# Combining a pair of head quads from the pv bank, with three ScalarE operations on GpSimd and new slots for the interleaved jobs

**Profiler page.** How to read it: one execution, slowest core, us unless ns; L and a number is a source line. 1 busy time by engine, 2 the same in 40 slices (tenths; PEclk the granted TensorE clock), 3 DMA queues, 4 the chain that set the end, 5 groups by cost and what they waited for, 6 DMA issues and landing times.

```text
span 569.5 us, 13271 instructions
## 1 busy us (share of the span) xinstructions
PE 529.5 (93%) x4229; PEld 334.3 (59%) x4229; DVE 442.7 (78%) x805; ACT 383.8 (67%) x707; POOL 277.4 (49%) x314
## 2 busy tenths in 40 slices
PE   8899999999999889997999979999799989899997
PEld 6564556665666565664666656566466656354556
DVE  4888886898788986899778997789968887776114
ACT  6347778777876658775676747767487777667732
POOL 3946434576247814566335743367234782107211
PEclk9989999999999989999999989999899999898999
DMA  6773064615355243523446133470425424340201
GB/s 205 203 242 95 3 150 114 231 33 135 101 156 174 59 131 76 224 74 75 111 113 232 28 94 93 114 258 2 120 70 141 157 59 131 79 168 0 88 9 37
DMA packets 34367, 65.29 MB, mean 115 GB/s; under 512 B 9810, under 2 KB 11930, under 8 KB 32282
## 3 DMA queue, kind: packets, MB, share of 16 engines
q1 hardware_dynamic: 34330, 64.81, 38.7%
HBM read 34.65 MB, written 4.44 MB: 69 GB/s over the span
## 4 chain that ended last, share of the span: by engine, by line
PE 67%; DVE 12%; POOL 9%; issue 6%; ACT 2%; DMA 1%; SPq 0%; DVEq 0%; POOLq 0%; ACTq 0%
PE pv L560 16%; PE st L546 13%; PE misc L673 9%; PE nat L529 8%; PE misc L645 7%; DVE neg_max L1037 7%; PE misc L632 7%; POOL b_part L1334 3%; POOL b_part L1329 3%; POOL y L1322 2%; DVE y L1103 2%; ACT probs L861 2%; DVE stats L1048 2%; PE misc L609 1%; PE nat L585 1%
## 5 line engine op out<-in xcount | busy, mean ns | idle before, releaser
L1037 DVE TENSOR_REDUCE neg_max<-nat 128x1 f32<-128x512 f32 x512 | 328.4, 679 | 64.1 <-PE nat L529 62.2
L861 ACT ACTIVATE probs<-st 128x512 f32<-128x512 f32 x505 | 289.9, 598 | 123.7 <-PE st L546 111.5
L529 PE MATMUL nat<-ks,qs 63*128 63x512 f32 x512 | 241.3, 495 | 13.0 <-DVE neg_max L1037 10.4
L546 PE MATMUL st<-qs,ks 64*128 64x512 f32 x505 | 233.2, 489 | 4.6 <-ACT probs L861 3.9
L546 PEld LDWEIGHTS st<-qs,ks 64*128 64x128 f32 x505 | 92.1, 189 | 78.6 <-ACT probs L861 54.4
L560 PE MATMUL pv<-probs,vs 128*32 128x512 f32 x1024 | 126.0, 610 | 0.0
L529 PEld LDWEIGHTS nat<-ks,qs 63*128 63x128 f32 x512 | 94.2, 188 | 29.4 <-DVE neg_max L1037 22.6
L673 PE MATMUL misc<-w_in 64*128 64x256 f32 x512 | 75.6, 387 | 0.0
L1305 POOL TENSOR_TENSOR attnT<-pair_ctx,inv_sum 128x512 f32<-128x512 f32 x15 | 19.3, 1285 | 113.1 <-DMA inv_sum<-inv_dram 113.1
L560 PEld LDWEIGHTS pv<-probs,vs 128*32 128x32 f32 x1024 | 27.0, 110 | 55.8 <-issue 44.4
L673 PEld LDWEIGHTS misc<-w_in 64*128 64x128 f32 x512 | 54.4, 195 | 6.3 <-issue 0.8
(11 more groups left out here) (152 smaller groups left out, 695.7 us busy)
## 6 DMA issues: line engine op xcount, KB each, us to landing
ks<-hi SPq DMA_DIRECT2D x64, 128.0 KB, 2.6
qs<-hi SPq DMA_DIRECT2D x64, 128.0 KB, 2.5
w_in<-w SPq DMA_DIRECT2D x8, 1024.0 KB
w_in<-w2T SPq DMA_DIRECT2D x8, 1024.0 KB
ctx_in<-ctxT SPq DMA_DIRECT2D x8, 512.0 KB, 3.8
ks<-lo SPq DMA_DIRECT2D x32, 128.0 KB, 2.6
qs<-lo SPq DMA_DIRECT2D x32, 128.0 KB, 2.5
y<-x SPq DMA_DIRECT2D x8, 512.0 KB, 3.5
```

The lines of the kernel that those rows point to most:

```text
L529: mm(ring(at)[:, :], qs[rows, 2 * g + jj, c * P:(c + 1) * P], ks[rows, 2 * g + jj, :], start=True, stop=True).then_inc(nat_done, 1)
L546: mm(st_of(u, prep)[:, :], ks[rows, 2 * g + jj, kc * P:(kc + 1) * P], qs[rows, 2 * g + jj, :], start=True, stop=True).then_inc(st_done, 1)
L861: act.activation(probs[kc % 4][:, j, :], st_of(u, prep)[:, :], ACT.Exp).then_inc(exp_done, 1)
L1037: dve.tensor_reduce(neg_max[:, g % 2, col:col + 1], ring(at_nat(n))[:, :], AX.X, ALU.max, negate=True).then_inc(max_done, 1)
```

**Starting point.**

| | before |
|---|---|
| median of 3 runs | 575.1 us (575.05 to 575.94) |
| the profiled execution | 571.25 us, span 569.5 us |
| mean granted clock of TensorE | 0.979 |
| TensorE (PE) busy | 529.5 us (93%) |
| VectorE (DVE) busy | 442.7 us (78%) |
| ScalarE (ACT) busy | 383.8 us (67%) |
| GpSimd (POOL) busy | 277.4 us (49%) |

**Reference program.**

```python
def layernorm(x): return (x - x.mean(-1)) / sqrt(x.var(-1) + 1e-5)

def xattn(q, ctx):                      # q, ctx: (8, 512, 256)
    qh = heads(q @ Wq.T + bq) / 4       # 16 heads of 16
    kh = heads(ctx @ Wk.T + bk)
    vh = heads(ctx @ Wv.T + bv)
    return unheads(softmax(qh @ kh.T) @ vh) @ Wo.T + bo

def ffn(x):                             # item g has W1[g] (1024x256), W2[g] (256x1024)
    h1 = einsum('gmh,goh->gmo', x, W1) + b1[:, None]
    return einsum('gmo,gho->gmh', h1, W2) + b2[:, None]

x = x + xattn(layernorm(x), ctx)
out = x + ffn(layernorm(x))
```

**Modification.**

- The VectorE operation that combines a pair reads the odd quad from the pv bank in PSUM and no longer from its copy `odd_sum` in SBUF. The copy is still made, for the sums. The next pair's first `pv` now waits for the combine (`odd_out`) where it waited for the copy (`odd_copied`).
- The masks of the even quad (`mask_even`) and the rounded half of the context (`ctx_split`) are computed by GpSimd where ScalarE did it, with other waits; `even_quad` waits for the mask before it.
- The jobs have new slots, and the transfers and GpSimd's work have a new order within a turn.
- In the part ahead of the turns (cut below) the first transposed maxima are taken one `nat` earlier, with their own bank.

```diff
@@ -66,25 +66,24 @@
 RING = UNITS + QUADS
 TURN_AFTER = 2
 
-XT_AT = (0, 1)
-K_AT = (3, 4, 4, 4, 5, 5, 6, 7, 7, 8, 8, 9)
-Q_AT = (12, 12, 12, 13, 13, 13, 15, 15, 15, 16, 16, 17)
-WO_AT = (19, 20, 21, 21, 22, 23, 24, 24)
-V_AT = (28, 28, 29, 29, 30, 31, 32, 32)
-YT_AT = (34, 34)
-Z_AT = (36, 36, 36, 37, 38, 39, 40, 41)
-W21_AT = (44, 45, 47, 48, 52, 52, 53, 55, 55, 57, 57, 59, 60, 61, 61, 62, 62, 62)
-
-EVEN_AT = (24, 50)
-MASK_AT = (29, 58)
-ODD_AT = (35, 2)
-PAIR_AT = (39, 9)
-INVERT_AT = (59, 7)
-Y_NORM_AT = (32, 32)
-CTX_AT = 40
-X_STATS_AT = (33, 35)
-X_AGGREGATE_AT = 50
-X_NORM_AT = (57, 61)
+XT_AT = (0, 0)
+K_AT = (3, 3, 4, 4, 5, 5, 7, 7, 7, 8, 8, 8)
+Q_AT = (11, 12, 12, 13, 13, 14, 15, 15, 16, 16, 17, 17)
+WO_AT = (19, 19, 21, 21, 22, 23, 24, 24)
+V_AT = (28, 28, 28, 29, 30, 31, 32, 32)
+YT_AT = (35, 35)
+Z_AT = (37, 37, 38, 38, 40, 40, 41, 41)
+W21_AT = (44, 45, 46, 47, 48, 49, 51, 52, 53, 54, 55, 56, 57, 58, 59, 60, 61, 62)
+
+EVEN_AT = (18, 50)
+MASK_AT = (19, 51)
+ODD_AT = (36, 2)
+PAIR_AT = (37, 3)
+INVERT_AT = (48, 7)
+Y_NORM_AT = (32, 33)
+X_STATS_AT = (46, 50)
+X_AGGREGATE_AT = 52
+X_NORM_AT = (58, 58)
 
 LAST_ST = 42
 LAST_WO_BANKS = (5, 6)
...
@@ -422,38 +421,35 @@
                     return
                 if post:
                     stack_quad(b, 3)
-                if load:
-                    wait_apart(sp, ctx_ready, b + 1)
-                    load_ctx(b + 2)
-                if post:
                     gather_sums(b - 1, 1)
                     save_inverse(b - 1, 1)
                 store_max(b, 1)
                 if post:
                     spread_inverse(b - 1, 1)
+                    wait_apart(sp, w21_done, 2 * b)
+                    wait_apart(sp, b2_part_ready, b)
+                    load_ffn(b)
+                store_max(b, 2)
+                if prep:
+                    stack_quad(b + 1, 0)
+                    stack_quad(b + 1, 1)
+                store_max(b, 3, prep)
+                gather_sums(b, 0)
                 if load:
                     wait_apart(sp, norm_ready[0], 4 * (b + 2))
                     load_x(b + 2)
-                if post:
-                    wait_apart(sp, w21_done, 2 * b)
-                    wait_apart(sp, b2_part_ready, b)
-                    load_ffn(b)
                 if prep:
-                    stack_quad(b + 1, 0)
-                store_max(b, 2)
-                gather_sums(b, 0)
-                store_max(b, 3, prep)
-                if prep:
-                    stack_quad(b + 1, 1)
+                    stack_quad(b + 1, 2)
                 if post:
                     store_out(b - 1, 0)
                     store_out(b - 1, 1)
-                if prep:
-                    stack_quad(b + 1, 2)
+                if load:
+                    wait_apart(sp, ctx_ready, b + 1)
+                    load_ctx(b + 2)
                 load_y(b)
+                save_inverse(b, 0)
                 if prep:
                     store_max(b + 1, 0)
-                save_inverse(b, 0)
                 spread_inverse(b, 0)
 
...
@@ -554,7 +550,7 @@
                     if g % 2:
                         wait(pe, even_out, pair + 1)
                     else:
-                        wait(pe, odd_copied, pair)
+                        wait(pe, odd_out, pair)
                 wait(pe, exp_done, UNITS * b + 4 * n + 4)
                 for j in range(4):
                     last = mm(pv_bank[32 * j:32 * j + 32, :], vs[:, kc, 4 * g + j, :],
...
@@ -891,14 +888,8 @@
                 n = 2 * b + pair
                 wait(act, pv_done, 16 * b + 8 * pair + 4)
                 wait(act, sums_in, 32 * n)
+                wait(act, even_masked, n)
                 act.activation(even_sum[:, :], pv_bank[:, :], ACT.Copy).then_inc(even_out, 1)
-
-            def mask_even(b, pair):
-                n = 2 * b + pair
-                wait(act, even_out, n + 1)
-                wait(act, odd_out, n)
-                act.activation(even_ctx[:, :], even_sum[:, :], ACT.Copy,
-                               scale=half_lo[:, 0:1]).then_inc(even_masked, 1)
 
             def odd_quad(b, pair):
                 n = 2 * b + pair
@@ -947,9 +938,8 @@
                     for pair in range(2):
                         if u == EVEN_AT[pair]:
                             even_quad(b, pair)
-                        if u == MASK_AT[pair]:
-                            mask_even(b, pair)
                     if not prep and u == MASK_AT[1] + 1:
+                        wait(act, even_out, 2 * b + 2)
                         wait(act, sums_in, 32 * (2 * b + 1))
                         wait(act, odd_out, 2 * b + 1)
                         act.activation(odd_sum[:, :], even_sum[:, :], ACT.Copy,
@@ -964,8 +954,6 @@
                         odd_quad(b, 0)
                     if post and u == YT_AT[-1]:
                         yT_copy(b - 1, 0, 0)
-                    if load and u == CTX_AT:
-                        ctx_split(b + 2)
                     if load and u == X_NORM_AT[0]:
                         wait(act, yT_done, 2 * b if post else 0)
                         wait(act, xT_done, 2 * (b + 2))
...
@@ -1088,7 +1076,7 @@
                 wait(dve, odd_copied, n + 1)
                 wait(dve, even_masked, n + 1)
                 wait(dve, attn_ready, n)
-                dve.scalar_tensor_tensor(pair_ctx[:, :], odd_sum[:, :], half_hi[:, 0:1], even_ctx[:, :],
+                dve.scalar_tensor_tensor(pair_ctx[:, :], pv_bank[:, :], half_hi[:, 0:1], even_ctx[:, :],
                                          ALU.mult, ALU.add).then_inc(odd_out, 1)
 
             def invert(b, pair):
...
@@ -1297,12 +1286,25 @@
                                  v_nat[:, :, 64 * g:64 * g + 64].rearrange("p c (h d) -> p c h d", h=4))\
                     .then_inc(v_stacked, 1)
 
+            def mask_even(b, pair):
+                n = 2 * b + pair
+                wait(pool, even_out, n + 1)
+                wait_apart(pool, odd_out, n)
+                pool.tensor_scalar(even_ctx[:, :], even_sum[:, :], half_lo[:, 0:1], None,
+                                   ALU.mult).then_inc(even_masked, 1)
+
             def divide(b, pair):
                 n = 2 * b + pair
                 wait(pool, inv_ready, 16 * n + 16)
                 wait(pool, odd_out, n + 1)
                 wait(pool, wo_done, 2 * b)
                 pool.tensor_tensor(attnT[:, pair, :], pair_ctx[:, :], inv_sum[:, :], ALU.mult).then_inc(attn_ready, 1)
+
+            def ctx_split(b):
+                wait_apart(pool, ctx_loaded, 16 * (b + 1))
+                wait_apart(pool, v_done, 2 * b)
+                wait_apart(pool, qk_done, 4 * b)
+                pool.tensor_copy(ctx_hi[:, :, :], ctx_in[:, :, :]).then_inc(ctx_hi_ready, 1)
 
             def ctx_rest(b):
                 wait(pool, ctx_hi_ready, b)
@@ -1341,9 +1343,11 @@
                 if not prep:
                     v_stack(b, 3)
                     divide(b - 1, 1)
+                    mask_even(b, 0)
                     inverse_root(1, b - 1)
                     b2_parts(b)
                     add_b2(b - 1)
+                    mask_even(b, 1)
                     divide(b, 0)
                     add_bo(b)
                     return
@@ -1351,25 +1355,31 @@
                     xT_split(b + 1)
                 if post:
                     v_stack(b, 3)
+                if prep:
+                    qk_split(b + 1, 1)
+                if post:
                     divide(b - 1, 1)
                 if prep:
-                    qk_split(b + 1, 1)
                     qk_split(b + 1, 0)
+                mask_even(b, 0)
                 if post:
                     inverse_root(1, b - 1)
                 b2_parts(b)
                 if post:
                     add_b2(b - 1)
                 if load:
-                    ctx_rest(b + 2)
                     inverse_root(0, b + 2)
-                add_bo(b)
                 if prep:
                     v_stack(b + 1, 0)
                     v_stack(b + 1, 1)
+                if load:
+                    ctx_split(b + 2)
+                    ctx_rest(b + 2)
                 divide(b, 0)
                 if prep:
                     v_stack(b + 1, 2)
+                mask_even(b, 1)
+                add_bo(b)
 
             pool.memset(ident[:, :], 0.0).then_inc(pool_set, 1)
             pool.memset(neg_half[:, :], -0.5).then_inc(pool_set, 1)
```

More of the change, by code:

```diff
@@ L364, in stack_quad, with store_max @@
                                      src[rows, which, g // 2, :].bitcast(F32)).then_inc(stacked[g], 16)
-            def store_max(b, g, prep=True):
-                wait_apart(sp, max_done, RING * (b + g // 3) + at_maxT(g, prep) + 1)
+            def store_max(b, g, prep=True, at=None):
+                wait_apart(sp, max_done, RING * (b + g // 3) + (at_maxT(g, prep) if at is None else at) + 1)
                 wait_apart(sp, st_done, UNITS * (b - 1) + 16 * g + 16)
@@ L495, in _ @@
             load_ctx(1)
```

(24 more changed lines are left out.)

**Outcome.** New time over old: 0.9546, so faster.

The changed kernel takes 548.88 us (median of 4 runs, 547.03 to 550.25) against 575.08 us: a ratio of 0.9546, 95% interval 0.9508 to 0.9583, or 26.2 us less.

What follows compares the result with a forecast made beforehand. TensorE was taken to bound the steady turns, its cadence breaking once a turn. Removing 1.93 + 1.49 + 1.4 = 4.8 us in four turns gave 575.1 - 19.2 = 555.9 us, forecast 556 us, range 549 to 565.

Steps and rivals of the forecast that it cites:

- The main cause: Mid-turn combine of pair 0, both large inputs in SBUF: 4.87 us beside GpSimd in four of seven turns, median 826 ns.
- ScalarE's relief: Two masks and the context's rounding go to GpSimd, off the path that sets the end; GpSimd's queue gets longer.
- VectorE's delay reaches TensorE: Score banks undrained during the slow combine: 1.93 and 1.49 us idle, 1.4 us clock loss; 4.8 us in four turns.
- PSUM as input keeps the combine out of GpSimd's way: Combine with its large input from PSUM: about 0.75 us expected beside a busy GpSimd, so waits and dip go.
- The pv job's new wait costs nothing: Next pv job waits for the combine, not ScalarE's copy; combine in slot 37, pv in slot 42, no cost expected.
- the new slots and moves: New slots within a turn may give back or cost a microsecond or two; put at zero.
- Slower side: GpSimd delivers a mask late, VectorE waits, 2 us more in each of seven turns, about 589 us; slower given 0.05.

**Why the prediction had the cause right and the size wrong.**

**The main cause.** A batch item is one turn of 64 slots, into which all jobs are placed. The combine of a pair of head quads, a VectorE instruction with two large inputs in SBUF, was held up by GpSimd in four turns and took 4.87 us. With the old SBUF operands left as they were, and that combine moved from slot 39 to slot 43, where GpSimd is idle, it took 0.74 us and the kernel fell from 575.5 to 554.0 us. That is 21.5 us, over four fifths of the 26.2 us that the whole change gives. ScalarE's relief, the new order of transfers and the PSUM operand are not needed for it.

**VectorE's delay reaches TensorE: right.** VectorE drains the score banks in order, so a blocked combine stopped the bank ring. The prediction priced this at 1.93 us of idle TensorE before a score product, 1.49 us before the matmuls that wait for VectorE's output sum, and 1.4 us of lowered clock: 4.8 us in each of four turns, 19.2 us in all, taken off 575.1 us. With only the combine moved out of GpSimd's way, three of the four long turns went from 68.2 or 68.3 us to 63.5 us, which is 4.75 us, and the fourth to 64.5 us. The items in the sum were each off a little: in the changed kernel 0.8 to 0.9 us of the 1.49 us stays, as VectorE's output sum waits for GpSimd's add, and the lowered clock cost about 1.5 us where 1.4 us had been read, since half speed had begun just before TensorE went on at 201.82. The slow combine that the prediction shows ends at 198.58 by its own row (193.71 + 4.87), 0.55 us behind GpSimd's last instruction and not 0.47 us, which changes no item.

**PSUM as input keeps the combine out of GpSimd's way: right.** Fifteen combines took 0.74 to 0.75 us, also inside a busy stretch of GpSimd. The Trainium skill's page SBUF — State Buffer, section Who interferes with whom, says that a VectorE instruction with two SBUF inputs contends with a GpSimd instruction that reads SBUF, and one with at most one SBUF input, outside certain modes, does not. The trace agrees: 4.87 us with two SBUF inputs beside GpSimd's adds, 0.74 us with one of them in PSUM.

**The pv job's new wait costs nothing: right for the changed slots, and half the story.** The pv job is the product of the probabilities with the values, which writes the PSUM bank that the combine now reads. The prediction looked at pair 0 alone (combine in slot 37, pv in slot 42) and did not name pair 1, whose combine the change moves from slot 9 to slot 3 while the pv job stands in slot 10. The PSUM input alone, in the old slots, took 564.4 us: pv waited 1.1 to 1.8 us a turn for the combine of pair 1. With that combine moved to slot 6 as well, the kernel took 557.0 us. A part of what the new slots are worth is that they make the PSUM operand free.

**The step that failed: the new slots and moves were put at zero.** In place of nothing the runs show about 5 us for them in the time. Removing the blocking alone, by the later slot, gave 21.5 us where the sum had 19.2 us, and the changed kernel, at 548.9 us, is 5.1 us below that kernel's 554.0 us; these 2.3 and 5.1 us make up the miss of 7 us. In the six middle turns of the traces this difference is 4.7 us. A second comparison, on one chip, has the PSUM input in both kernels: 557.0 us with the old slots and only the combine of pair 1 moved to slot 6, against 549.1 us. Of these 7.9 us the middle turns hold 2.3 us, and 4 us lie behind them, at a granted clock of 0.90 against 0.96. A long turn falls from about 63.5 us to 62.8 or 62.9 us in most cases, and the two short turns from 61.4 us in the kernel before to 60.9 and 60.7 us. Of the 5.3 us by which the mean long turn got shorter, the three items above make up about 4.1 us (1.93 + 0.65 + 1.5, an estimate), and the rest lies elsewhere in the turn. Which of the new slots, the order of transfers, the order of GpSimd's work or the moved rounding gives it was not taken apart.

**The operand and the slots are two ways out of the same blocking.** With the SBUF operand put back into the changed kernel, that is with the new slots and moves alone, the kernel took 554.2 us, and its combines 1.21 us at the median. So the slots and moves alone give 21.3 us, the later slot alone 21.5 us, and the PSUM operand with pair 1 out of pv's way 17.6 us. These do not add up, for each of them removes the long stall. Of the kernels run only the changed one took 549 us.

**The clock as the profile showed it was too good for the kernel before.** The sum was taken off a median of 575.1 us, with rows from an execution of 571.25 us whose mean granted clock was 0.979. Fourteen further executions of the kernel before had 0.964 to 0.976 and took 573.0 to 577.2 us. The step from 0.979 to 0.973, the median, is about 0.006 x 573 = 3.4 us (an estimate) that the trace did not show. Of the 26.2 us between the medians the two traces account for 21.3 us; the rest probably goes with such drops, but where they lie no trace here shows. In the traces every drop of the middle turns stood in the four turns of the slow combine and vanished with it, in all six kernels run in its place.

**ScalarE's relief.** The prediction put the masks and the rounded context off the critical path. With the masks back on ScalarE the turns kept their length (62.9 against 62.8 us), in line with that, but the median was 554.9 us at a lower mean clock. Whether moving the masks buys something through the clock stays open. The move of the context's rounding was not tried by itself.

**Slower side.** The prediction's way to a slower time, GpSimd delivering a mask late, did not come about in any size: it shows as one VectorE wait of 0.3 us in the whole trace.

**What to carry to other kernels.**

Look for single VectorE instructions whose maximum is far above their median, and see what GpSimd runs beside them; where both large inputs lie in SBUF, moving the instruction by a few slots into a gap of GpSimd, or taking one input from PSUM, removes the wait (here 4.87 to 0.74 us, and 4.75 us in most of the four turns). An operand taken from a PSUM bank holds that bank longer, so move the instruction well ahead of the bank's next writer in the same step, or part of the gain goes to a new wait (here 1.1 to 1.8 us a turn, about 7 us of time). A forecast that takes a sum from one profiled execution should compare its time and its granted clock with those of the timed ones.

**What the runs showed of the hardware.**

**A blocked instruction can be passed over several times.** In the kernel before the combine stood at 193.71, 0.1 us into the second of four adds that GpSimd runs back to back with a longer subtraction behind them, until 198.03. It got in only behind all of them: the rest of that add, two more adds and the subtraction. The Trainium skill's page SBUF — State Buffer, section SBUF: two separate sides, says that whichever of the two starts first holds the shared ports for its whole instruction, and the other is blocked meanwhile. By that rule the wait would be the rest of one add, 0.6 us (an estimate from the four adds' 2.79 us); this trace shows 4.3 us, and the measurement decides. In an earlier turn of the same kernel the same combine beside the same adds got in after the first one. The timeline of the kernel before:

```profile
129.76 3.32 POOL L1322 TENSOR_TENSOR y<-y,b_all 128x256 f32<-128x256 f32 x4
...
130.18 0.93 DVE L1091 SCALAR_TENSOR_TENSOR pair_ctx<-odd_sum,half_hi,even_ctx 128x512 f32<-128x512 f32 x1
```

There the combine took 0.93 us, and the four adds 3.32 us where they take 2.79 us in the turn of the slow combine: GpSimd paid 0.5 us. What decides between the two was not settled. In the changed kernel with the SBUF operand no combine took over 1.62 us.

**The mask costs GpSimd 1.57 us and ScalarE 0.72 us** for the same 128 x 512 elements (medians of 16, in the changed kernel and in the one with the masks back on ScalarE).

**Drops of the granted clock are not tied to this stall alone.** No kernel without the long stall had one in its middle turns, but all of them had some ahead of and behind those turns, where the granted clock was between 0.90 and 0.98 for the same matmuls. Behind the middle turns that scatter came to 4 us between two kernels whose turns differ by half a microsecond.
